# Feed-forward weights outside the ring, GpSimd's splits at a later place, first transfers regrouped

### What does this kernel compute?

```
# x: (64, 64, 256), cond: (64, 64)
h = x * (cond @ norm_w.T + 1) * rsqrt(mean(x*x))          # stage A
val, gate = split(h @ up_w.T)                              # up_w: 2048 x 256
x = x + quantised(val * gelu(gate)) @ quantised(down_w).T
x = x + alpha_a * attention(gamma_a * rmsnorm(x) + beta_a) # stage B, 16 heads
h = gamma_f * rmsnorm(x) + beta_f                          # stage C
x = x + alpha_f * (silu(h @ gate_w.T) * (h @ hidden_w.T) @ out_w.T + out_b)
x = layernorm(x) * w + b, with tanh(cond @ lin_w.T + lin_b)
Wd_b = Wd + 0.1 * (cond @ Wdd.T + bdd)                     # one pair of matrices for each sequence,
Wu_b = Wu + 0.1 * (cond @ Wdu.T + bdu)                     # the "hypernetwork"
x = x + relu(x @ Wd_b.T + bd) @ Wu_b.T + bu                # stage D
```

### Which lines change?

The three pieces of feed-forward weights (`w_ffn`) no longer take slots of the ring. They are loaded into `wc_raw`, at the place of `wc_lo` in a room that stage A uses first: piece 0 may be loaded once the condition products have read `condw_in`, piece 1 once the second tile is quantised, piece 2 once all up products of stage A are done. Behind the weights of stage A the ring holds hypernetwork pieces alone. GpSimd subtracts in place (from `wc_raw` to `wc_lo`), and begins only when all eight masked-key operations have been made. The condition, the norm weights and the first half of the turned tokens come in one transfer (`first`, 128 partitions, with zeros beside the condition) in place of two, and the first quarter of the up weights in one transfer of 512 KB in place of two of 256 KB. The norm weights, left out of `condw_in`, are read from `first`. The names of the small tensors that were padded to eight columns are left out here.

```diff
-FFN_AFTER = 7
-HYPER_PIECE = [3 + k + (3 if k >= FFN_AFTER else 0) for k in range(CHUNKS)]
-FFN_PIECE = [3 + FFN_AFTER + i for i in range(3)]
+HYPER_PIECE = [3 + k for k in range(CHUNKS)]
...
-          condw_in, gelu, prod_01, quant, q_t, wd_q, base_in, a_hi, a_lo), (wc_hi, wc_lo) = shared(
+          gelu, quant, q_t, wd_q, base_in, _, condw_in, _, prod_01, a_hi, a_lo), (_, wc_raw), (wc_hi, wc_lo) = shared(
             "ffn_pad",
             [("ones", [P, P], F32), ("ident_bf", [P, P], BF16),
-             *((n, [P, TILES], F32) for n in ("absmax", "q_step", "q_inv", "y_scale")),
-             ("part_max", [P, TILES, QUARTERS], F32), ("abs_sum", [P, 2], F32),
-             *((n, [P, 1], F32) for n in ("w_scale", "w_rec")), ("condw_in", [C, NB + 8 * D], F32),
-             ("gelu", [P, 3, QW], F32), ("prod_01", [P, 2, FF], F32),
-             ("quant", [P, 2, FF], BF16), ("q_t", [P, 2, FC, P], BF16), ("wd_q", [P, FC, D], BF16),
-             ("base_in", [P, 4, D], F32), ("a_hi", [P, TILES, DC, P], F32R), ("a_lo", [P, TILES, DC, P], F32R)],
+             *((n, [P, 8], F32) for n in ("absmax", "q_step", "q_inv", "y_scale")),
+             ("part_max", [P, TILES, QUARTERS], F32), *((n, [P, 8], F32) for n in ("abs_sum", "w_scale", "w_rec")),
+             ("gelu", [P, 3, QW], F32), ("quant", [P, 2, FF], BF16), ("q_t", [P, 2, FC, P], BF16), ("wd_q", [P, FC, D], BF16),
+             ("base_in", [P, 4, D], F32), ("after_base", [P, 1016], F32),
+             ("condw_in", [C, 7 * D], F32), ("after_condw", [P, D], F32), ("prod_01", [P, 2, FF], F32),
+             ("a_hi", [P, TILES, DC, P], F32R), ("a_lo", [P, TILES, DC, P], F32R)],
+            [("no_raw", [P, 3, PIECE], F32), ("wc_raw", [P, 3, PIECE], F32)],
             [("wc_hi", [P, 3, PIECE], F32R), ("wc_lo", [P, 3, PIECE], F32R)])
-        (km0, prod_23), (act_hi, act_lo) = shared(
-            "km_pad", [("km0", [P, 4, DC * BS, L], F32), ("prod_23", [P, 2, FF], F32)],
+        (first,), (km0, prod_23), (act_hi, act_lo) = shared(
+            "km_pad", [("first", [P, NB + D + DC * BT], F32)],
+            [("km0", [P, 4, DC * BS, L], F32), ("prod_23", [P, 2, FF], F32)],
...
+        cond_in, norm_in = first[0:C, 0:NB], first[0:C, NB:NB + D]
+        x_t_in = [first[:, NB + D:].rearrange("p (c t) -> p c t", c=DC), hb[1][:, :, :]]
...
-                    elif before in FFN_PIECE:
-                        sp.wait_ge(ffn_lo_made, 2 * (FFN_PIECE.index(before) + 1))
                     else:
                         sp.wait_ge(hy_done, HYPER_PIECE.index(before) + 1)
                     load(piece, w_hyper[k])
 
                 def load_ffn(i):
-                    sp.wait_ge(hy_done, HYPER_PIECE.index(FFN_PIECE[i] - SLOTS) + 1)
-                    load(FFN_PIECE[i], w_ffn[i])
+                    if i == 0:
+                        sp.wait_ge(ct_rows_done, 1)
+                    elif i == 1:
+                        sp.wait_ge(quant_done, 2)
+                    else:
+                        sp.wait_ge(a_up_done, QUARTERS * TILES)
+                    sp.dma_start(wc_raw[:, i], w_ffn[i]).then_inc(ffn_ld[i], 16)
 
                 def load_x(g):
                     sp.dma_start(X[:, 2 * g:2 * g + 2], x[g]).then_inc(x_ld[g], 16)
 
-                def load_x_t(g):
-                    sp.dma_start(hb[g][:, :, :], x_turned[g]).then_inc(xt_ld[g], 16)
-
                 def load_up(q):
                     sp.dma_start(slot_of(q // 2)[:, (q % 2) * 1024:(q % 2 + 1) * 1024], w_up[q]).then_inc(up_ld[q], 16)
 
-                sp.dma_start(condw_in[:, 0:NB + D], cond_w[:, 0:NB + D]).then_inc(cond_in_ld, 16)
-                load_x_t(0)
+                sp.dma_start(first[:, :], first_in).then_inc(first_ld, 16)
...
-                load_x_t(1)
+                sp.dma_start(hb[1][:, :, :], x_turned).then_inc(xt_ld, 16)
                 load_x(1)
-                sp.dma_start(condw_in[:, NB + D:NB + 8 * D], cond_w[:, NB + D:NB + 8 * D]).then_inc(condw_ld, 16)
+                sp.dma_start(condw_in[:, :], cond_w).then_inc(condw_ld, 16)
                 load(DOWN, w_down)
                 load_hyper(0)
                 load_hyper(1)
                 sp.dma_start(wb[:, :, :, :].rearrange("p a c d -> p (a c d)"), w_attn).then_inc(wb_ld, 16)
                 load_hyper(2)
                 sp.dma_start(base_in[:, :, :], w_base).then_inc(base_ld, 16)
+                load_ffn(0)
                 load_hyper(3)
+                load_ffn(1)
                 load_hyper(4)
+                load_ffn(2)
+                load_hyper(5)
                 store_chunks(0)
-                load_hyper(5)
-                load_hyper(6)
-                load_ffn(0)
-                store_chunks(1)
-                load_ffn(1)
-                load_ffn(2)
-                load_hyper(7)
-                store_chunks(2)
-                load_hyper(8)
-                load_hyper(9)
-                store_chunks(3)
-                load_hyper(10)
-                load_hyper(11)
-                load_hyper(12)
-                store_chunks(4)
-                load_hyper(13)
-                load_hyper(14)
-                store_chunks(5)
-                load_hyper(15)
+                for i in range(1, 6):
+                    load_hyper(2 * i + 4)
+                    load_hyper(2 * i + 5)
+                    store_chunks(i)
...
+                pool.wait_ge(km_made, 4 * BLOCKS)
                 for i in range(3):
                     for half in range(2):
                         cols = slice(half * 1024, (half + 1) * 1024)
                         pool.wait_ge(ffn_hi_made, 2 * i + half + 1)
-                        pool.tensor_tensor(wc_lo[:, i, cols], slot_of(FFN_PIECE[i])[:, cols], wc_hi[:, i, cols].bitcast(F32),
+                        pool.tensor_tensor(wc_lo[:, i, cols], wc_raw[:, i, cols], wc_hi[:, i, cols].bitcast(F32),
                                            ALU.subtract).then_inc(ffn_lo_made, 1)
...
-                act.dma_start(up_in(0, 0), w_up[0][:, 0:512]).then_inc(up_first_ld, 16)
-                act.dma_start(up_in(0, 1), w_up[0][:, 512:1024]).then_inc(up_ld[0], 16)
+                act.dma_start(slot_of(0)[:, 0:1024], w_up[0]).then_inc(up_ld[0], 16)
...
-                    if q == c == 0:
-                        act.wait_ge(up_first_ld, 16)
-                    else:
-                        act.wait_ge(up_ld[q], 16)
+                    act.wait_ge(up_ld[q], 16)
                     act.activation(wa_hi[:, q, c], up_in(q, c), ACT.Identity).then_inc(up_hi_made, 1)
...
-                    act.wait_ge(*loaded(FFN_PIECE[i]))
+                    act.wait_ge(ffn_ld[i], 16)
                     cols = slice(half * 1024, (half + 1) * 1024)
-                    act.activation(wc_hi[:, i, cols], slot_of(FFN_PIECE[i])[:, cols], ACT.Identity).then_inc(ffn_hi_made, 1)
+                    act.activation(wc_hi[:, i, cols], wc_raw[:, i, cols], ACT.Identity).then_inc(ffn_hi_made, 1)
...
-                    if t % 2 == 0:
-                        dve.wait_ge(xt_ld[t // 2], 16)
+                    if t == 0:
+                        dve.wait_ge(first_ld, 16)
+                    if t == 2:
+                        dve.wait_ge(xt_ld, 16)
...
-                    for j in range(4):
-                        ins = pe.matmul(bank_s[32 * j:32 * (j + 1), :], cond2[0:C, :], condw_in[:, NB + j * 512:NB + (j + 1) * 512],
+                    pe.matmul(bank_s[0:32, 0:D], cond2[0:C, :], norm_in, start=True, stop=True)
+                    pe.matmul(bank_s[0:32, D:2 * D], cond2[0:C, :], condw_in[:, 0:D], start=True, stop=True)
+                    for j in range(1, 4):
+                        ins = pe.matmul(bank_s[32 * j:32 * (j + 1), :], cond2[0:C, :], condw_in[:, j * 512 - D:(j + 1) * 512 - D],
                                         start=True, stop=True)
...
-                pe.wait_ge(cond_in_ld, 16)
+                pe.wait_ge(first_ld, 16)
                 for c in range(DC):
-                    ins = pe.matmul(ct0_ps[:, c], condw_in[:, NB + c * P:NB + (c + 1) * P], condw_in[:, 0:NB], start=True, stop=True)
+                    ins = pe.matmul(ct0_ps[:, c], norm_in[:, c * P:(c + 1) * P], cond_in, start=True, stop=True)
```

More of the change, by code:

```diff
@@ L82, with build @@
 QUERY, KEY, VALUE = range(3)
-def build(nc, x, x_turned, consts, cond_w, w_up, w_down, w_attn, w_ffn, w_hyper, w_base, out):
+def build(nc, x, x_turned, first_in, consts, cond_w, w_up, w_down, w_attn, w_ffn, w_hyper, w_base, out):
     adapter = nc.dram_tensor("adapter_weights", (2 * NB, HYPER), F32, kind="Internal").ap()
@@ L202, in build @@
         o_ps = [bank[:, :].rearrange("p (w c s l) -> p w c s l", w=2, c=DC, s=2) for bank in (bank_o, bank_u1)]
-        cond_in_ld, condw_ld, small_ld, base_ld, wb_ld = (
-            sem(n) for n in ("cond_in_ld", "condw_ld", "small_ld", "base_ld", "wb_ld"))
+        condw_ld, small_ld, base_ld, wb_ld = (
+            sem(n) for n in ("condw_ld", "small_ld", "base_ld", "wb_ld"))
```

(26 more changed lines are left out.)

### What does the profiler show before the change?

The page is one execution under the profiler, slowest core; times in us unless marked ns, Lnnn a source line. Parts: engine busy times, 40 slices in busy tenths (PEclk is TensorE's granted clock), DMA queues, the critical chain, the costliest instruction groups (busy, mean ns, idle before and its releaser), DMA issues.

```text
span 157.1 us, 2945 instructions; the slowest of 8 cores (154.3 to 157.1 us)
## 1 busy us (share of the span) xinstructions
PE 135.0 (86%) x1128; PEld 99.5 (63%) x1128; DVE 91.6 (58%) x177; ACT 79.7 (51%) x162; POOL 53.8 (34%) x65
## 2 busy tenths in 40 slices
PE   7649997999979994926999999879999999997862
PEld 2237755757628742511885566557999898996651
DVE  0064687698695258760199567387367397733520
ACT  3174567674528799517337653565343424343341
POOL 3034658000200006936560000203325158998200
PEclk9955999999999999585799999999999999999999
DMA  5899999976878999978378999960379000000021
GB/s 118 199 315 260 184 419 340 298 269 225 267 152 242 282 348 305 234 260 309 73 263 234 307 399 300 349 223 8 63 173 360 9 0 2 4 0 0 0 71 67
DMA packets 9006, 31.15 MB, mean 198 GB/s; under 512 B 1312, under 2 KB 3936, under 8 KB 6304
## 3 DMA queue, kind: packets, MB, share of 16 engines
q1 hardware_dynamic: 8704, 30.44, 63.2%
q10 hardware_dynamic: 288, 0.52, 1.4%
HBM read 28.34 MB, written 2.62 MB: 197 GB/s over the span
## 4 chain that ended last, share of the span: by engine, by line
PE 58%; DMA 17%; DVE 10%; ACT 7%; issue 4%; POOL 1%; POOLq 0%; SPq 0%; DVEq 0%; ACTq 0%
DMA ring<-w_ffn 8%; PE bank_u L75 8%; PE bank_h L1094 8%; PE bank_u L76 7%; PE bank_u L77 7%; DMA ring<-w_hyper 5%; DMA hb<-x_turned 4%; PE bank_g L1208 2%; DVE km L874 2%; PE bank_p L75 2%; PE bank_p L77 2%; PE bank_p L76 2%; PE bank_u L1114 2%; PE bank_t L1101 2%; ACT wd_q L502 1%
## 5 line engine op out<-in xcount | busy, mean ns | idle before, releaser
L1094 PE MATMUL bank_h<-ring,small 128*32 128x512 f32 x128 | 18.4, 649 | 7.9 <-DMA ring<-w_hyper 4.8
L444 POOL TENSOR_TENSOR act_lo<-act_f,act_hi 128x256 fp32r<-128x256 f32 x16 | 11.8, 736 | 21.4 <-ACT act_hi L677 21.4
L391 POOL TENSOR_SCALAR mean_sq<-sumsq 128x2 f32<-128x2 f32 x6 | 1.1, 191 | 51.0 <-ACT xn L477 50.4
L437 POOL TENSOR_TENSOR wc_lo<-ring,wc_hi 128x1024 fp32r<-128x1024 f32 x6 | 14.2, 2394 | 6.2 <-ACT wc_hi L528 6.1
L75 PE MATMUL bank_u<-wa_hi,a_hi 128*128 128x512 f32 x22 | 10.4, 474 | 3.8 <-ACT a_hi L488 3.8
L520 ACT ACTIVATE hy_out<-bank_h 128x512 f32<-128x512 f32 x16 | 9.5, 595 | 4.9 <-PE bank_h L1094 4.8
L611 ACT ACTIVATE prob<-prob 128x512 f32<-128x512 f32 x8 | 5.0, 627 | 13.5 <-DVE prob L885 13.5
L677 ACT ACTIVATE act_hi<-act_f 128x256 fp32r<-128x256 f32 x16 | 6.7, 419 | 8.9 <-DVE act_f L953 8.9
L874 DVE TENSOR_SCALAR km<-k_raw,small 128x512 f32<-128x512 f32 x8 | 5.4, 744 | 9.8 <-ACT k_raw L599 9.8
L75 PE MATMUL bank_u<-h_hi,wc_hi 128*128 128x256 f32 x32 | 9.3, 292 | 1.1 <-ACT h_hi L532 0.9
L76 PE MATMUL bank_u<-wa_lo,a_hi 128*128 128x512 f32 x22 | 9.6, 438 | 0.0
(11 more groups left out here) (195 smaller groups left out, 386.2 us busy)
## 6 DMA issues: line engine op xcount, KB each, us to landing
ring<-w_hyper SPq DMA_DIRECT2D x16, 1024.0 KB, 9.1
ring<-w_ffn SPq DMA_DIRECT2D x3, 1024.0 KB, 7.8
adapter_weights<-hy_out SPq DMA_DIRECT2D x32, 64.0 KB, 5.8
ring<-w_up SPq DMA_DIRECT2D x3, 512.0 KB, 9.5
ring<-w_down SPq DMA_DIRECT2D x1, 1024.0 KB, 15.1
wb<-w_attn SPq DMA_DIRECT2D x1, 1024.0 KB, 18.4
wd<-adapter_weights SPq DMA_DIRECT2D x2, 512.0 KB, 6.6
wu<-adapter_weights SPq DMA_DIRECT2D x2, 512.0 KB, 7.7
```

The lines of the kernel that those rows point to most:

```text
L437: pool.tensor_tensor(wc_lo[:, i, cols], slot_of(FFN_PIECE[i])[:, cols], wc_hi[:, i, cols].bitcast(F32), ALU.subtract).then_inc(ffn_lo_made, 1)
L444: pool.tensor_tensor(act_lo[:, m], act_f[:, m % 2], act_hi[:, m].bitcast(F32), ALU.subtract).then_inc(act_lo_made, 1)
L1094: ins = pe.matmul(bank_h[32 * j:32 * (j + 1), :], cond2[:, :], slot_of(HYPER_PIECE[k])[:, j * 512:(j + 1) * 512], start=True, stop=True)
```

### What were the times without the change?

| | |
|---|---|
| time, median of 3 runs | 158.5 us (158.4 to 159.56) |
| profiled execution: its own time | 158.99 us |
| profiled execution: span of its slowest core (core 5) | 157.1 us |
| spans of the other seven cores | 154.3 to 155.7 us |
| TensorE matmul busy | 135.0 us (86%) |
| VectorE, ScalarE, GpSimd busy | 91.6, 79.7, 53.8 us |
| mean granted TensorE clock, core 5; the other cores | 0.946; 0.978 |
| DMA | 31.15 MB, mean 198 GB/s |

### What was expected?

The prediction saw the path bound mid-kernel by the shared ring of four slots, behind the feed-forward weights' load. About 7.5 us of gains, less 0.5 us and about 1 us, gave 6 us saved: 152.5 us, range 149.5 to 156.5 us.

### What happened to the run time?

The edit saved 3.2% of the run time.

The changed kernel takes 0.968 of the time of the kernel before, with a 95% interval of 0.962 to 0.974. Its two undisturbed executions took 153.8 and 154.6 us, against 158.4 to 160.3 us before; in three others two or four of the cores ran at a granted clock of 0.82 to 0.83, so the plain median of its five, 164.3 us, is no measure of the change. The profiled execution took 153.8 us, with a span of 152.2 us on its slowest core, core 7; the other seven took 146.7 to 151.1 us.

The account below looks back on a forecast made before the run.

Parts of the forecast that it names:

- The wait of 4.37 us, taken away in full: Mid-kernel, TensorE waits for a hypernetwork piece sharing ring slots with feed-forward weights; the whole 4.37 us was counted as saved.
- Weights moving into the DMA's early gaps as the way there: Feed-forward weights, loaded early into their own room, move with bytes unchanged into DMA gaps before 47 us and near 75 us.
- About 2 us from the clock: Between 63 and 79 us the granted clock falls to 5 to 8 tenths; a steady clock was estimated to save about 2 us.
- Half of the 2.28 us wait for ScalarE's copy: Mid-kernel, TensorE waits 2.28 us for ScalarE's copy of a hypernetwork result; half counted as saved, the copies keeping their place.
- 1 us to a full DMA: DMA, nearly full after the weights move, was expected to give back about 1 us of the saving.
- Nothing counted for the masked keys: Three masked-key operations, 3.37 us beside GpSimd's splits, get quicker, but TensorE has other work then; no saving counted.
- 0.5 us charged for the first transfers: At the start, norm product and first weight copy wait for larger transfers; a loss of 0.5 us was charged.

### Why was the prediction right in its sum and wrong in part of its reasons?

Predicted were 152.5 us, 6 us saved; measured was a ratio of 0.968, which is 5.1 us of 158.5 us. The direction and the size were right, the account behind them only in part. Between the two slowest cores the terms that the profiles show are 4.37 us of a wait gone, 2.1 us of clock and 0.07 us of a second wait, less 1.25 us of a new one: 5.3 us, where the spans differ by 4.9 us (157.1 and 152.2 us). That the sum held was in part luck: it has no term for the splits' new place, so it would have promised the same 6 us with the splits begun early, and that kernel took 1.009 of the time before.

**The main cause.** TensorE's wait of 4.37 us for hypernetwork piece 7 is gone, and with it most of the low clock that followed, because that piece no longer waits behind late feed-forward weights and for the slot of piece 6: it is issued by 48.1 us instead of 64.21 us. But this reaches the end of the kernel only because GpSimd's splits no longer meet the masked keys. With the splits begun early and all else changed, the kernel took 1.009 of the time before; with the splits late but the weights loaded at their old places, ahead of piece 7, it took 0.988 (0.978 to 0.999), even with the first store of results ahead of them; with both, 0.968. Neither half alone brings what the two bring together. In the kernel before every core paid chiefly for one or the other: on six of them TensorE waited 2.43 to 4.95 us for piece 7, and on the two where it waited only 1.7 us the last three splits met the keys, which took 6.17 us, and TensorE stood another 1.5 and 1.41 us behind them.

**The wait of 4.37 us, taken away in full: right.** The prediction put it down to the slots, and to GpSimd's splits that free them. In the code the splits hold back only pieces 8 to 10; piece 7 waited for the slot of piece 6. The runs put it more narrowly still: a slot freed earlier is of little use while 2 MB of weights are ahead in the queue. With the weights in their own room, but issued ahead of piece 7, TensorE waited 5.36 us; with piece 7 issued ahead of two of the three, the gain was back at 0.966. The Trainium skill (DMA: Bandwidth & Descriptors, section "Queues, rings and completion order") says that SyncE has one queue row and that each DMA engine takes the descriptors of a ring in order; the traces agree, as the piece issued 5.2 us sooner behind the same weights reached its product only 0.9 us sooner.

**Weights moving into the DMA's early gaps as the way there: right in part.** The gaps did fill, but a gain as large (0.966) was there with late weights too, once piece 7 went ahead of two of them and the first store of results ahead of all three. With early weights and that store ahead of the last of them it was 0.953. So the early place seems to be worth some 2 us (0.013 of 159 us): with late weights ScalarE waited 3.51 us for one of them and TensorE 2.45 us behind it. The order of some later loads differs too between these two kernels.

**About 2 us from the clock: right.** TensorE's busy time fell from 135.0 to 132.9 us on the slowest cores (all eight cores: 134.1 to 135.4 us before, 130.3 to 132.9 us after), and the low clock in the middle shrank from four slices to one.

**Half of the 2.28 us wait for ScalarE's copy: wrong.** It is still 2.21 us, since ScalarE's two weight copies still stand ahead of the hypernetwork copy. The prediction saw the weights' load behind it; but in the kernel before, the load landed at 59.74 us and ScalarE was busy with other work until 59.75 us, so an earlier landing could free nothing. A wait of 1.25 us came on top ahead of the product before: a store, now issued behind two 1 MB loads, landed after 11.58 us, and ScalarE needs its buffer back. With this store issued ahead of those loads the kernel took 0.953, 2.4 us less than the changed one. The prediction charged 1 us to a full DMA; the loss came about through the place of one store in the queue, and was the larger one.

**Nothing counted for the masked keys: wrong, and the largest error.** The prediction let them get quicker and said that TensorE had other work meanwhile. That was read from the slowest core of the kernel before, where TensorE's wait for piece 7 put the keys off until five splits were done and one key met one split (3.78 us for the four). With that wait gone the keys come while the last three splits run: begun early, these stretched the keys to 6.16 us, TensorE waited 2.81 and 1.41 us and then ran at a low clock, and the kernel lost 6.6 us against the changed one. With only the last three splits held behind the keys it took 0.972. So the term was not zero: without the splits' new place, the other half of the change is a loss. Cores 0 and 6 of the kernel before showed it already (6.17 us). The Trainium skill (SBUF — State Buffer, section "Who interferes with whom") says that GpSimd and VectorE share one pair of ports, held for a whole instruction, and that a `tensor_scalar` of VectorE in its two-port mode is among those that can contend for it. The traces agree: a masked key took 484 ns alone and up to 2594 ns beside a split of 2.4 us, and in the changed kernel a reduction that reads PSUM, at 80.21 us beside the splits (76.92 to 90.95 us), kept its 0.68 us.

**0.5 us charged for the first transfers: open.** With these transfers cut as before, the kernel took 0.959 (0.952 to 0.967), which would make the charge 1.4 us; but the intervals overlap, and the first hypernetwork product starts at 30.70 us in the changed kernel and at 30.65 us with the transfers cut, in the mean of eight cores.

Not tried was the splits' new place with the weights still in the ring.

### What carries over to other kernels?

A load that is needed late, issued ahead of one that is needed soon on the same queue, delayed it here even in a room of its own (a wait of 5.36 us): look at the place in the queue first, and at the buffer second. When a wait is taken out, ask what the work behind it will now run beside; here the keys came forward into the splits, and a harmless overlap became a loss. Read more than the slowest core: two others showed that loss before the change. A small store behind large loads held its buffer for 11.58 us here, so put it ahead of them.

### What did the runs show of the hardware that had not been expected?

A VectorE operation of 484 ns with both sides in SBUF became 2594 ns beside a GpSimd subtraction of 2.4 us: it ended 0.3 us after that subtraction, so it waited for a whole one, not for a share. Beside three subtractions back to back VectorE got one such operation in at each change: of four, the first waited for the rest of one subtraction, the next two for a whole one each, and the fourth ran behind the last. A store of 64 KB issued behind 2 MB of loads took 11.58 us to land, against a median of 4.9 us for such stores in the same run. After waits of 2.81 and 1.41 us TensorE took 1.97 us, at a granted clock of 0.50, for eight matmuls that take 1.05 us at the full clock.
